# Adding the expert rows straight into the output tensor instead of into a buffer of sums that is copied at the end

### What is the reference?

```python
def _L1_ffn_ref(x, Wg, bg, W1, b1, W2, b2):
    gate_logits = xf @ Wg + bg
    top_w, top_i = jax.lax.top_k(gate_logits, 2)
    top_w = jax.nn.softmax(top_w, axis=-1)
    w_dense = jnp.sum(jax.nn.one_hot(top_i, E, dtype=xf.dtype) * top_w[..., None], axis=1)
    for e in range(E):
        h = jax.nn.gelu(xf @ W1[e] + b1[e], approximate=False)
        out = out + w_dense[:, e:e + 1] * (h @ W2[e] + b2[e])
...
x = x + _L1_ffn_ref(_layernorm(x, axis=-1)[None], ...)[0]
return x
```

### What was edited?

The gate stores the residual into the output tensor itself: 24 whole blocks, and then the 53 rows of the last block. The store of zeros and the buffer `sums` are gone. The 56 scatters add into the output, and destinations above row 3124 are now out of bounds and dropped (`oob_is_err=False`). The copy at the end and the semaphore that started it are gone; the sync queue now ends after the weights that it loads.

```diff
@@ gate1
-            s.dma_start(dram.acc[0:NB * P, :].rearrange("(b p) d -> p b d", p=P), c.x[:, :, :]).then_inc(stored, 16)
-            s.dma_start(dram.acc[NB * P:(NB + 1) * P, :], c.zero[:, 0:D]).then_inc(stored, 16)
+            s.dma_start(out[0:(NB - 1) * P, :].rearrange("(b p) d -> p b d", p=P), c.x[:, 0:NB - 1, :]).then_inc(stored, 16)
+            s.dma_start(out[(NB - 1) * P:sh.N, :], c.x[0:sh.LAST, NB - 1, :]).then_inc(stored, 16)
@@ experts1, sync
-            s.wait_ge(final, 2)
-            s.dma_start(out.rearrange("n d -> (n d)").rearrange("(p f) -> p f", p=P),
-                        dram.acc[0:sh.N, :].rearrange("n d -> (n d)").rearrange("(p f) -> p f", p=P)).then_inc(final, 16)
-            s.wait_ge(final, 18)
+            s.wait_ge(e_in, 16 * X)
@@ experts1, gpsimd
-                g.indirect_dma_start(dram.acc, bass.IndirectOffsetOnAxis(ap=c.tok_to[:, n:n + 1], axis=0), y[:, n % 2, :],
-                                     None, bounds_check=(sh.NB + 1) * P - 1, oob_is_err=True,
-                                     compute_op=ALU.add).then_inc(sent[n % 2], 16)
+                g.indirect_dma_start(out, bass.IndirectOffsetOnAxis(ap=c.tok_to[:, n:n + 1], axis=0), y[:, n % 2, :],
+                                     None, bounds_check=sh.N - 1, oob_is_err=False, compute_op=ALU.add).then_inc(sent[n % 2], 16)
...
-            g.sem_inc(final, 2)
@@ program
-    dram.acc = scratch("sums", [(sh.NB + 1) * P, sh.D], F32)
```

More of the change, by code:

```diff
@@ L1706, in _, with gate1 @@
             root.vector(v)
-def gate1(nc, sh, c, dram, wg, bg, eb1, eb2, ew1):
+def gate1(nc, sh, c, dram, wg, bg, eb1, eb2, ew1, out):
     D, NB, X, MT = sh.D, sh.NB, sh.X, sh.MT
@@ L1970, in experts1 @@
         sent = [sem(f"e_sent{j}") for j in range(2)]
-        names = ("e_xturn", "e_xT_done", "e_up", "e_act", "e_w1_done", "e_down", "e_y", "e_final")
-        xturn, xT_done, up, act, w1_done, down, y_done, final = (sem(n) for n in names)
+        names = ("e_xturn", "e_xT_done", "e_up", "e_act", "e_w1_done", "e_down", "e_y")
+        xturn, xT_done, up, act, w1_done, down, y_done = (sem(n) for n in names)
         ticks = cx.sem("ticks")
@@ L2203, in program @@
         c.e1 = sb("e1", [P, sh.X, sh.D // P, sh.H1], F32)
-        gate1(nc, sh, c, dram, wg, bg, eb1, eb2, ew1)
+        gate1(nc, sh, c, dram, wg, bg, eb1, eb2, ew1, out)
         c.e2 = sb("e2", [P, sh.X, sh.H1 // P, sh.D], F32)
```

### What did one profiled run look like?

How to read it: one execution, slowest core, us unless ns; L and a number is a source line. 1 busy time by engine, 2 the same in 40 slices (tenths; PEclk the granted TensorE clock), 3 DMA queues, 4 the chain that set the end, 5 groups by cost and what they waited for, 6 DMA issues and landing times. The chain is left out here.

```text
span 2827.9 us, 51203 instructions
## 1 busy us (share of the span) xinstructions
PE 2325.3 (82%) x10461; PEld 1540.2 (54%) x10462; DVE 1297.1 (46%) x3598; ACT 799.0 (28%) x2273; POOL 1513.4 (54%) x1602
## 2 busy tenths in 40 slices
PE   4688777766888699688888887999999756999997
PEld 1244444435666588366666652333333245888886
DVE  6433333334666323444444434777777543222221
ACT  4655555550111256212222220000000011333332
POOL 1677777772111111477777765777777411444442
PEclk7666767778999799799999999999999957999998
DMA  2233333335777200343444355777777664222223
GB/s 58 57 100 100 99 100 102 104 95 180 207 217 214 63 12 19 112 117 116 120 116 120 116 100 166 208 208 208 208 208 209 142 214 131 36 35 34 33 35 70
DMA packets 221630, 338.39 MB, mean 120 GB/s; under 512 B 99738, under 2 KB 131310, under 8 KB 221510
## 3 DMA queue, kind: packets, MB, share of 16 engines
q0 software_dynamic: 83968, 229.76, 29.4%
q1 hardware_dynamic: 137346, 107.60, 13.3%
q10 hardware_dynamic: 260, 0.40, 0.1%
HBM read 261.27 MB, written 82.87 MB: 122 GB/s over the span
## 5 line engine op out<-in xcount | busy, mean ns | idle before, releaser
L1371 POOL DMA_INDIRECT g_grows<-table,g_idx x832 | 790.7, 950 | 319.7 <-issue 173.7
L1383 PE MATMUL g_psA<-g_grows,g_hot 128*128 128x256 f32 (+1 forms) x1664 | 704.6, 525 | 136.4 <-DMA g_grows<-table,g_idx 108.5
L1383 PEld LDWEIGHTS g_psA<-g_grows,g_hot 128*128 128x128 f32 x1664 | 273.9, 194 | 486.1 <-DVE agg L1403 201.5
L690 POOL DMA_INDIRECT spread_rows<-pay,placei x416 | 407.5, 980 | 139.9 <-issue 84.5
L1403 DVE TENSOR_TENSOR agg<-g_psA,agg 128x512 f32 x416 | 287.0, 690 | 126.9 <-PE g_psA L1383 81.3
L578 DVE TENSOR_SCALAR hot<-row,base,rec_w 128x128 bf16<-128x128 f32 x416 | 148.5, 357 | 323.0 <-DMA spread_rows<-pay,placei 304.5
L1403 DVE TENSOR_TENSOR xn<-g_psA,xn 128x256 f32 x416 | 176.1, 423 | 262.0 <-PE g_psA L1383 237.9
L620 PE MATMUL psG<-xs,hotT 128*128 x1248 | 262.4, 355 | 14.7 <-ACT pay L665 3.9
L815 PE MATMUL r_psA<-r_rows,r_hot 128*128 128x256 f32 x900 | 219.7, 389 | 66.5 <-DVE r_hot L883 60.2
L2129 POOL DMA_INDIRECT sums<-e_y,token_to x56 | 125.6, 2243 | 255.7 <-DVE e_y L2102 247.7
L665 ACT ACTIVATE pay<-psG,rec_w 128x256 f32<-128x256 f32 x416 | 195.3, 475 | 113.3 <-PE psG L620 94.0
(11 more groups left out here) (333 smaller groups left out, 2765.8 us busy)
## 6 DMA issues: line engine op xcount, KB each, us to landing
r_rows<-spread_rows SPq DMA_DIRECT2D x225, 257.0 KB, 2.9
e<-in_L_ffn_W_dram SPq DMA_DIRECT2D x16, 1024.0 KB
g_grows<-table,g_idx POOLq DMA_INDIRECT x832, 3.6
rec_w<-records SPq DMA_DIRECT2D x416, 2.0 KB
spread_rows<-pay,placei POOLq DMA_INDIRECT x416, 2.5
table<-g_out SPq DMA_DIRECT2D x25, 256.0 KB
sums<-x SPq DMA_DIRECT2D x1, 3200.0 KB
tokens<-x_pay SPq DMA_DIRECT2D x5, 640.0 KB
```

What stands on the lines that cost most here:

```text
L690: g.indirect_dma_start(dram.spread, bass.IndirectOffsetOnAxis(ap=place[:, j:j + 1], axis=0), pay[:, j, :], None, bounds_check=sh.E - 1, oo ...
L1371: g.indirect_dma_start(m.rows[:, j, :], None, m.table, bass.IndirectOffsetOnAxis(ap=m.idx[:, j:j + 1], axis=0)).then_inc(m.row_in[j], 16)
L1383: t.matmul(m.psA[:, j % m.B, 0:m.F], m.hot[:, j, :], m.rows[:, j, :], start=True, stop=True).then_inc(m.summed, 1)
```

### How fast was the old version?

| what | value |
|---|---|
| median of three runs | 2828.72 us |
| the profiled execution's own time | 2829.7 us |
| its span | 2827.9 us |
| TensorE busy | 2325.3 us (82%) |
| GpSimd busy | 1513.4 us (54%) |
| issue of the stores of the residual and of the zeros | from 2261.33 us |
| first scatter issued | 2393.3 us |
| last scatter issued | 2811.34 us |
| copy to the output issued | 2815.13 us |

### What was predicted before the run?

TensorE was taken to pace the expert stage, with the final copy wholly on the path behind the last scatter. Removing it (9.2 us) gives about 2819.5 us, dropped rows (1 us) 2818.5 us; range 2815 to 2822 us.

### Faster or slower?

The kernel needs nearly the same time, 0.32% less.

| | before | after |
|---|---|---|
| median of seven runs | 2829.55 us | 2820.66 us |
| ratio of the times, 95% interval | | 0.9968 (0.9956 to 0.9979) |
| span of the profiled execution | 2827.9 us | 2822.8 us |
| last weighting (VectorE, `e_y`) starts | 2808.94 us | 2811.51 us |
| from there to the end of the span, "the tail" | 19.0 us | 11.3 us |

The account below looks back on a forecast made before the run.

Parts of the forecast that it names:

- the gain lies at the end, and the stage itself stays as it is: Expert stage and end: TensorE keeps the stage's pace, only the scatters' destination changes; what is removed at the end lies wholly on the path.
- the copy is worth 9.2 us: End of kernel: without the copy the span ends at 2818.7 us, so 9.2 us are gained, from 2828.7 to about 2819.5 us.
- a fixed closing: End of kernel: the 3.9 us from the copy's last packets to the span's end would follow the last scatter's packets instead.
- the dropped rows give some 1 us, within 0 to 3: Last tiles: the last scatters have nothing but dropped rows and could land sooner, 0 to 3 us, 1 us likeliest.
- neither the output as a target nor the bounds check costs GpSimd anything: Expert scatters: dropping costs GpSimd nothing visible; they take 2243 ns and wait for VectorE, which would hide a few tenths more.
- slower scatters could end the stage later than before: Expert stage: each landing over 3 us slower, serialized scatters outlast TensorE's tile time, ending at about 2840 us; slower given 0.03.

### Why the prediction's sum came close and its largest term did not

The change let the expert scatters add into the output itself, dropped the padding rows, and took away the last copy. Forecast were 2818.5 us, with 2815 to 2822 us as the range; measured were 2820.66 us, 8.9 us below the 2829.55 us of before. The direction and the place of the gain were right; the largest term was mis-sized.

- **That the gain lies at the end, and the stage itself stays as it is: right.** From the first weighted tile to the last it is 417.0 us before and after, the gate takes 130.6 us from the store of the residual to the first weighting in both, and 7.7 of the 8.9 us, all that the profiles can place, lie behind the last weighting.
- **That the copy is worth 9.2 us: wrong, it is worth 5.8 us.** The step that failed took the 3.9 us between the copy's last packets and the end of the span for a fixed closing that would follow the last scatter instead. Most of those 3.9 us were the copy's own: its last bytes show in the slice up to 2824.0 us, the sync engine saw it end at 2827.0 us, and only 0.9 us of barriers came after that. And what comes behind the scatters is something else, namely GpSimd's closing instruction of 6.26 us. It ran beside the copy before (from 2815.2 us, while the copy took until 2827.0 us) and ends the kernel now (2815.8 to 2822.1 us). With the copy alone left out, the stretch from the last weighting to the end fell from 19.0 to 13.2 us, and the median from 2826.28 to 2820.55 us. 11.9 us of copy went, and 6.3 us of closing came out from its shadow. Where the sync engine instead of GpSimd waited for the last scatters, that closing began sooner and the stretch fell to 9.8 us; behind GpSimd's last preparation it was 6.3 us as before.
- **That the dropped rows give some 1 us, within 0 to 3: right in kind, 1.9 us in size.** The last two scatters belong to tiles without a pair; their packets carry 0.00 MB where one of them had 0.13 MB. With the dropping alone, the copy kept, the stretch from the last weighting to the end fell from 19.0 to 17.0 us: the last scatter was issued 1.26 us behind the last weighting instead of 2.40, and what followed it, the copy, was issued 2.77 us after it instead of 3.79.
- **That neither the output as a target nor the bounds check costs GpSimd anything: right.** A scatter takes it 2229 ns, against 2243 ns before.
- **That slower scatters could end the stage later than before: did not come.** They land in 4.4 us (median) before and after, inside the 7.65 us from one tile to the next. The 2840 us that were named for this case had not been worked out from rows.

The forecast gain in time was 10.2 us, 9.2 from the copy and 1 from the dropping; the profiles have 5.8 and 1.9 us. The median moved by 8.9 us, of which the profiles explain 7.7; the interval of the ratio spans about 6 to 12 us, and the last weighting starts up to 3.4 us apart in six profiles of kernels that are alike up to there but for the gate's stores of the residual, so the 1.2 us between are not told from noise. With the measured terms the sum would have read 2821.0 us (2828.72 less 7.7), 2.5 us above the forecast. It was no further off because two misses went opposite ways: 3.4 us too much for the copy, 0.9 us too little for the dropping. With the copy alone put right it would have been 2821.9 us, just inside the range; that the forecast came so close is in part luck.

The main cause of the measured outcome: the kernel no longer waits 11.9 us for the last copy, but then it has to wait for the 6.3 us of GpSimd's closing work that the copy had covered, so the copy's going was worth 5.8 us; 1.9 us more come from dropped padding rows.

The Trainium skill, in DMA: Bandwidth & Descriptors, section Anatomy of one DMA, puts about 2 us of fixed cost on a DMA that GpSimd issues, most of it the confirmation that the last byte has landed, heaviest for HBM. Behind the last scatter of the kernel before, which is such a DMA, the trace does not show a confirmation of that length: its last bytes show in the slice up to 2814.8 us, and the copy that waited for it is issued at 2815.13 us. The copy, which the sync engine issues, shows 3.0 us between the slice of its last bytes (up to 2824.0 us) and the end of the wait (2827.0 us). So such a gap is not to be carried from one queue to another.

### What carries over to other kernels?

When a last transfer is taken away, the end does not move to the work before it plus the same closing: ask what every other engine does in the shadow of that transfer, down to the closing instructions that no timeline shows, and look them up by the line at which the phase is opened. An engine that issues many indirect DMAs can have microseconds of closing work behind its last instruction; it can help if another engine waits for its last transfers, so that this work starts at once. Here the stretch from the last weighting to the end was 9.8 instead of 11.1 to 11.3 us, by one profile each; the medians of the whole runs (2817.21 us, and 2816.67 us with GpSimd waiting and a small copy hidden beside its closing) do not show the difference. And where a small difference at the end of a long kernel is in question, measure from the last instruction that both have: here it showed the 1.9 us of the dropping, where the interval of the whole runs reached no change at all.

### What did the runs show of the hardware?

GpSimd's closing instruction is far from short: 6262 ns in the last phase, and the same to 1 ns whether the last scatters moved data or had all rows dropped. It is not the same in all phases. The kernel before, the ends of the two graph phases that share the 832 gathers of line 1371, and that of the gate, which has no indirect DMA:

```profile
L1420 POOLq DRAIN  x1: 15741/15741/15741, 1675.0 to 1675.0; - x1
```
```profile
L1603 POOLq DRAIN  x1: 15869/15869/15869, 2231.5 to 2231.5; - x1
```
```profile
L1714 POOLq DRAIN  x1: 483/483/483, 2308.7 to 2308.7; - x1
```

In the gather phases, where GpSimd does not wait for its gathers to land, the record starts while gathers are still being prepared. The last one of the first of these phases, and the DMA view from 1684 to 1692 us in slices of 0.2 us:

```profile
1681.08 0.95 POOL L1371 DMA_INDIRECT g_grows<-table,g_idx  x1 [0.30 <-issue]
```
```profile
DMA  2992999646992999299348954000000000000000
```

Behind the last preparation the closing takes 8.7 us here (1682.0 to 1690.7 us) and 10.0 us in the other gather phase (2237.4 to 2247.4 us), and it ends 1.7 and 1.6 us after the last packets (1689.0 and 2245.8 us). In the six profiles its record in these two phases lasts from 15.7 to 18.1 us, and it always ends 1.4 to 2.0 us after the last packets. So there it may well include waiting for the gathers under way, which no run tried. In the last phase, with the sync engine waiting for the scatters in its place, it ran 5 us past the landing of the last one. In both gather phases it is hidden: ScalarE comes to the end of them at 1708.2 and 2258.5 us only. What sets its length was not tried; by the number of indirect DMAs alone it does not go, as the phase opened at line 528 with the 416 scatters of line 690, which have landed before it starts, shows 2024 ns.

The Trainium skill, in VectorE: DVE Perf Modes, section The DRAIN you can't avoid, tells the drain behind each VectorE operation from a constant one of about 12 ns on all engines before and after a kernel. The drains at the end of a phase stand inside the kernel. Here the sync engine's takes 7 ns, GpSimd's 6262 ns and TensorE's 3832 ns, so such a drain has to be read engine by engine.

An indirect scatter whose 128 rows are all out of bounds is not free: GpSimd prepares it in the same 1.55 us as before, when the same rows were written behind those of the nodes, its 144 packets are still sent, and it lands after 2.7 us, against 3.7 us with 0.13 MB in the kernel without the copy.
